# Sweep starts of a float32 gate/up kernel: the rest features in a tile of their own, the first unit's copies ahead of them, and two blocks' loads and a store in another order

### What is the reference?

```python
def _L0_cond_ref(u, length, log_dt, C, log_A_real, A_imag, D):
    mask = (jnp.arange(Lq) < length[:, None]).astype(u.dtype)
    kernel = _get_kernel(log_dt, C, log_A_real, A_imag, Lq)   # per row, from 64 complex modes
    y = irfft(rfft(u * mask) * rfft(kernel))[..., :Lq] + u * mask * D[:, None]
    return y * mask[:, None, :]

def _L1_cond_ref(x, W_gate, W_up, W_down, A_gate, B_gate, A_up, B_up, A_down, B_down, lora_indices, layer_idx):
    gate = lora_add(einsum('bnh,fh->bnf', x, W_gate), x, A_gate, B_gate)
    up = lora_add(einsum('bnh,fh->bnf', x, W_up), x, A_up, B_up)
    return lora_add(einsum('bnf,hf->bnh', silu(gate) * up, W_down), silu(gate) * up, A_down, B_down)

x = x + _L0_cond_ref(...)
x = x + _L1_cond_ref(...)
```

### Which lines change?

The rest features get one tile, `rsg`, over `up1` instead of over `gq` and `up0`: group A in partitions 0 to 63, group B in 64 to 127. `c1` no longer waits for their stores; `c2` of a sweep's second block, which writes `up1`, does. `c1` of a sweep's first block stands ahead of `rest_parts` on ACT, and `d` ahead of `rest_act` on DVE. At the end of sweep one, `sums_out(19)` and the load of x B12 stand ahead of `store(19)` on SP, and unit u3 of block 20 stands ahead of `silu(19)` on ACT and of `mul(19)` and `act_sums(19)` on DVE.

```diff
-        rsg = [place(f"rsg{i}", ST + 4 * KB * i, [2, T]) for i in range(2)]
+        rsg = place("rsg", SPARE, [2, T])
...
+        def rest_rows(i):
+            return slice(i * FR, (i + 1) * FR)
...
             def second():
-                wait_lo("u3", FT - 1)
-                sp.wait_ge(s_swst, 16 * (piece(FT - 2) + 1))
-                x_again("B12")
                 wait_lo("lora", FT - 1)
...
                     x_again("B22")
+                    sums_out(n - 1)
                     sp.wait_ge(s_p, prod(FT - 1, "P1"))
                     x_again("B11")
+                    wait_lo("u3", FT - 1)
+                    sp.wait_ge(s_swst, 16 * (piece(FT - 2) + 1))
+                    x_again("B12")
                 if n % FT:
                     store(n - 1)
-                    sums_out(n - 1)
+                    if n != FT - 1:
+                        sums_out(n - 1)
...
             def rest_parts(u, x):
                 i = GRP[x]
                 act.wait_ge(s_p, pro(u, 7 + i))
-                function(rsg[i][0:FR, 0, :], ps[6 + i][0:FR, :], ACT.Silu).then_inc(s_rest, 1)
-                copy(rsg[i][0:FR, 1, :], ps[6 + i][FR:P, :]).then_inc(s_rest, 1)
+                act.wait_ge(s_tlo, 6 * (u + 1))
+                function(rsg[rest_rows(i), 0, :], ps[6 + i][0:FR, :], ACT.Silu).then_inc(s_rest, 1)
+                copy(rsg[rest_rows(i), 1, :], ps[6 + i][FR:P, :]).then_inc(s_rest, 1)
...
             def c1(n):
                 act.wait_ge(s_p, prod(n, "P5"))
                 if n % FT == 0:
-                    for r in range(2):
-                        act.wait_ge(s_rst[r], 16 * (u + 1))
                     act.wait_ge(s_tlo, 6 * (u + 1))
                     act.wait_ge(s_p, pro(u, 8))
...
             x_hi(0, "T4")
+            c1(0)
             rest_parts(0, "A")
...
                 x_hi(1, "T4")
+                c1(FT)
                 rest_parts(1, "A")
...
             for n in range(N):
+                if n == FT - 1:
+                    w_hi("u3", n)
                 if n % FT:
                     silu(n - 1)
-                w_hi("u3", n)
+                if n != FT - 1:
+                    w_hi("u3", n)
...
-                    c1(n)
+                    if n % FT:
+                        c1(n)
...
             def c2(n):
+                if f == 1:
+                    for r in range(2):
+                        dve.wait_ge(s_rst[r], 16 * (u + 1))
...
             x_lo(0, "T4")
+            d(0)
             rest_act(0, "A")
...
                 x_lo(1, "T4")
+                d(FT)
                 rest_act(1, "A")
...
+                if n == FT - 1:
+                    w_lo("u3", n)
                 if n % FT:
                     mul(n - 1)
                     if (n - 1) % FT % 2:
                         act_sums(n - 1)
-                w_lo("u3", n)
+                if n != FT - 1:
+                    w_lo("u3", n)
...
-                    d(n)
+                    if n % FT:
+                        d(n)
```

More of the change, by code:

```diff
@@ L717, in rest_store @@
                 sp.wait_ge(s_ract, 2 * u + i + 1)
-                sp.dma_start(acts_d[2 * u + i, FT, 0:FR], rsg[i][0:FR, 0, :]).then_inc(s_rst[i], 16)
+                sp.dma_start(acts_d[2 * u + i, FT, 0:FR], rsg[rest_rows(i), 0, :]).then_inc(s_rst[i], 16)
             def wait_lo(*key):
@@ L1881, in rest_act @@
                 dve.wait_ge(s_rest, 2 * (2 * u + i + 1))
-                V.tensor_tensor(rsg[i][0:FR, 0, :], rsg[i][0:FR, 0, :], rsg[i][0:FR, 1, :],
-                                ALU.mult).then_inc(s_ract, 1)
+                rows = rest_rows(i)
+                V.tensor_tensor(rsg[rows, 0, :], rsg[rows, 0, :], rsg[rows, 1, :], ALU.mult).then_inc(s_ract, 1)
             def d(n):
```

### What does the profiler show before the change?

One profiled execution on the slowest core, in us unless ns is written; L12 is line 12 of the kernel. 1 busy time (PEld: TensorE's weight loads), 2 busy tenths in 40 slices (PEclk: granted clock), 3 DMA queues, 4 the chain that ended last, 5 costly groups with the idle time before them and its releaser, 6 DMA issues.

```text
span 1700.3 us, 21976 instructions
## 1 busy us (share of the span) xinstructions
PE 1593.6 (94%) x8064; PEld 1361.3 (80%) x8064; DVE 1130.5 (66%) x1604; ACT 630.9 (37%) x828; POOL 245.8 (14%) x377
## 2 busy tenths in 40 slices
PE   2988979999999999879999999999899999999997
PEld 2988868888888888768888888887787877788886
DVE  6544586667777776777777777776666566666564
ACT  2211343333333333453333333334454344454341
POOL 6100021433542000000000000000112011212111
PEclk9999989999999999989999999999999999999999
DMA  8999654887787445525555555546687589688583
GB/s 310 364 331 329 222 176 156 242 238 209 204 199 211 151 153 188 171 71 177 176 179 176 177 176 174 175 142 250 229 291 252 179 269 322 224 291 271 161 281 118
DMA packets 206508, 366.23 MB, mean 215 GB/s; under 512 B 30434, under 2 KB 94754, under 8 KB 205858
## 3 DMA queue, kind: packets, MB, share of 16 engines
q1 hardware_dynamic: 174146, 296.60, 53.5%
q0 software_dynamic: 30080, 67.98, 13.3%
q10 hardware_dynamic: 2176, 0.26, 0.1%
HBM read 284.97 MB, written 113.54 MB: 234 GB/s over the span
## 4 chain that ended last, share of the span: by engine, by line
PE 45%; DMA 4%; DVE 3%; SPq 2%; issue 1%; POOL 1%; ACT 0%; DVEq 0%; ACTq 0%
PE ps L1034 45%; DMA rraw<-wd_sums 1%; SPq L861 1%; DVE alo L1766 1%; DVE res L1978 1%; DMA res<-y_first 1%; DMA y_first<-res 1%; DMA rraw<-wd 1%; DVE rlo L1766 0%; DMA out<-res 0%; POOL res L986 0%; POOL out L993 0%; POOL y_first L993 0%; ACT rhi L1272 0%; DMA act_sums<-gq 0%
## 5 line engine op out<-in xcount | busy, mean ns | idle before, releaser
L1034 PE MATMUL ps<-xhi,whi 128*128 128x512 f32 (+1 forms) x1080 | 421.4, 390 | 38.1 <-ACT cc L1272 19.6
L1034 PE MATMUL ps<-xlo,whi 128*128 128x512 f32 (+1 forms) x1080 | 419.9, 389 | 0.0
L1034 PE MATMUL ps<-xhi,wlo 128*128 128x512 f32 (+1 forms) x1080 | 418.6, 388 | 0.0
L1034 PE MATMUL ps<-ahi,rhi 128*128 128x512 f32 (+1 forms) x760 | 269.4, 366 | 10.3 <-ACT cc L1272 3.5
L1034 PEld LDWEIGHTS ps<-xhi,whi 128*128 128x128 f32 x1080 | 206.2, 191 | 80.2 <-DVE gq L1892 11.9
L1034 PE MATMUL ps<-alo,rhi 128*128 128x512 f32 (+1 forms) x760 | 269.5, 365 | 0.0
L1034 PEld LDWEIGHTS ps<-xhi,wlo 128*128 128x128 f32 x1080 | 206.0, 191 | 41.5
L1034 PEld LDWEIGHTS ps<-xlo,whi 128*128 128x128 f32 x1080 | 206.3, 191 | 37.2
L1034 PE MATMUL ps<-ahi,rlo 128*128 128x512 f32 x560 | 220.2, 393 | 0.0
L1272 ACT ACTIVATE rhi<-rraw 128x640 fp32r<-128x640 f32 (+2 forms) x168 | 109.3, 663 | 182.1 <-DMA rraw<-wd_sums 93.6
L1034 PEld LDWEIGHTS ps<-ahi,rhi 128*128 128x128 f32 x760 | 144.9, 191 | 35.0 <-issue 12.6
(11 more groups left out here) (183 smaller groups left out, 2223.5 us busy)
## 6 DMA issues: line engine op xcount, KB each, us to landing
raw<-wgu SPq DMA_DIRECT2D x84, 512.0 KB, 5.4
tt<-k_pad SPq DMA_DIRECT2D x64, 512.0 KB, 8.4
araw<-act_sums SPq DMA_DIRECT2D x104, 256.0 KB, 6.4
loraw<-bgu_sel SPq DMA_DIRECT2D x84, 256.0 KB, 5.3
act_keep<-up SPq DMA_DIRECT2D x42, 512.0 KB, 3.8
araw<-act_keep SPq DMA_DIRECT2D x78, 256.0 KB, 5.1
res<-y_first POOLq DMA_DIRECT2D x64, 256.0 KB, 4.9
rraw<-wd_sums SPq DMA_DIRECT2D x48, 320.0 KB, 3.7
```

Of the source, the lines that this page charges most:

```text
L1034: return nc.tensor.matmul(out, w, x, start=start, stop=stop, skip_group_check=True)
```

### How fast was the old version?

| what | value |
|---|---|
| median of three runs | 1710.28 us (1706.05 to 1713.11) |
| the profiled execution's own time | 1701.93 us |
| its span | 1700.3 us |
| PE busy | 1593.6 us (94%) |
| DVE busy | 1130.5 us (66%) |
| ACT busy | 630.9 us (37%) |
| DMA moved | 366.23 MB, mean 215 GB/s |

### What did the forecast say?

PE, busy 94% of the span, was taken as the bound, its longest wait being for `cc`. Gains of 11.2, 2.5 and 8.2 us sum to 21.9; 1710.28 - 21.9 = 1688.4 us, range 1680 to 1698.

### Faster or slower?

The edit saved 1.0% of the run time.

The changed kernel takes **1689.16 us** (median of four runs, 1684.75 to 1693.15). The kernel before, timed beside it, takes 1708.59 us (1706.05 to 1713.11). The ratio is 0.990 with a 95% interval of 0.9873 to 0.9927: faster by 0.7 to 1.3%, 12.5 to 21.7 us.

A forecast was written before the change was run, and what follows sets the result against it.

The forecast's parts named there:

- Part one: Start of sweep one: `c1` and `d` ahead of the rest features let P6 and P3 start sooner; gain 11.2 us.
- the rival in which P3 waits: Both sweep starts: P3 waits instead of P6, two microseconds more at each, 17.9 us left, 1692.4 us; chance 0.12.
- Part two: Start of sweep two: the same reordering of `c1` and `d`, P3 at 745.85 instead of 754.07; gain 8.2 us.
- Part three: Block 20: B12 and the sums' store go out sooner, u3 moves ahead, sweep two starts earlier; gain 2.5 us.
- The 11 us that the forecast put on B21's landing: Block 20: B21, issued near 678.3, lands by 689.3 and is copied by 691.2, before DVE wants it at 691.5.
- P4 of block 20: Block 20: the `gq` store behind B12 lands in 8.0 us, `d` starts at 684.7, PE stalls 3.4 us before P4.
- the wait of about 1 us forecast there: Start of sweep two: PE's wait goes down from 6.87 us to near 1 us.
- the one for `wlo`: After sweep two's start: PE waits longer for `wlo`, near 4 us where it idled 1.60 before.
- B12's move: Block 20, SP: B12 goes out at 675.9 instead of 683.18, ahead of `store(19)`; T1 at 687.0 instead of 688.41.
- The step that failed: Sweep one's start: block 1's units and SP's loads have time in hand and cost nothing; 0 in the sum.
- Block 1's own units have 2.5 us and more: Sweep one's start: the weight units for block 1 have at least 2.5 us in hand, so no cost was counted.
- their users come a block later, 21 us: SP at sweep one's start: loads behind `rest_act` come 11 us nearer their users, which are a block away; no cost.

The follow-up runs named there:

- starts alone: The changed kernel with block 20's order as in the kernel before, leaving the change at the two sweep starts; 1687.19 us, ratio 0.990 to the kernel before.
- the later first gather: The changed kernel with POOL's first sixteen gathers of sweep one started at P1 of block 1 instead of block 0; median 1683.33 us, ratio 0.9867.
- block 20 alone: The kernel before with only block 20's new order (`sums_out(19)` and x B12 ahead of `store(19)`, u3 earlier); 1701.47 us, ratio 0.9988.
- gathers one block on: The changed kernel with POOL's six later gathers (two of adapters, four of down weights) each started one block later; ratio 0.9927 to the kernel before.

### Why was the prediction right, and where it was wrong?

**Total.** 1688.4 us forecast, 1689.16 measured, and the sign and the 1680 to 1698 hold. The nearness is partly luck: 21.6 us were won where 21.9 were forecast, but about 6 us were given back where none was. The ratio allows 12.5 to 21.7 us and so fits 21.6 - 5.7 = 15.9 with room on both sides; when the changed kernel was run again the medians were 16.1 us apart.

**Part one, 11.2 forecast, 11.05 measured** (the 55.72 of before, from which it is taken, was 56.71 in another trace of the same order). P6 starts 0.77 us behind the end of P7's last pass (forecast 0.9), at the full clock as chosen, 1.00 where it was 0.50:

```profile
241.80:244.70 2.90, 2.90 (x12) 2.07 (x12) 2.90 (x3) 2.84 (x4) 1.59 (x3) 1.00 0.67 195
```

P3 finds its weights, by 0.7 us where 0.4 was forecast, so the rival in which P3 waits fell.

**Part two, 8.2 forecast, 7.9 measured.** P6 waits 2.27 us for u2's low part (forecast 2.4; 1.14 when run again, with P3 of sweep two no sooner), and the clock held, window 731.80 to 735.00:

```profile
731.80:735.00 3.20, 2.99 (x12) 2.11 (x12) 3.20 (x3) 2.44 (x4) 0.00 (x0) 1.00 0.00 0
```

**Part three, 2.5 forecast, 2.65 measured** (1.5 on the kernel before), with most steps about right. Add 4.54 us to a time of after, since B22 went out so much sooner (663.80 against 668.34): the sums' store 669.5 (forecast 669.6), `d` 684.8 (684.7), T1 687.1 (687.0). B12 went out at 674.4, sooner than 675.9, as its gate landed in 4.8 and not 6.3 us; but the `gq` store behind it took 9.0 us and not 8.0, and the two errors cancel.

The Trainium skill ("DMA: Bandwidth & Descriptors", section "Queues, rings and completion order") has a semaphore land only behind earlier writes of the same DMA engine. The rows agree in direction and give it a size: 7.3 us before, 8.0 with B12 behind the store, 9.0 with it ahead. They don't tell this rule from a store that merely shares the DMA engines with the megabyte, for which the same order of numbers would be expected. The 11 us that the forecast put on B21's landing had no row behind them; it took 10.0.

P4 of block 20 waited 3.55 us, forecast 3.4. The forecast missed that the clock then falls: the window from 683.5, two microseconds behind that wait, has 0.52, the lower of the two levels (1.2 GHz):

```profile
683.50:686.00 2.50, 2.50 (x8) 1.96 (x7) 2.40 (x2) 1.67 (x1) 0.00 (x0) 0.52 0.78 254
```

From P3 of block 19 to that of block 20 the trace has 5.4 us over 21.02, 1.9 more than the wait. This cost nothing, as DVE sets the pace behind it: block 20 ended at 690.16, 0.7 us behind the end of B21's low part (687.14 + 2.28 = 689.42), so the wait of about 1 us forecast there is absent, and the one for `wlo` is 3.30 (forecast near 4). Where the part was wrong is in what wins: B12's move, the piece costed step by step, is worth 0.0.

**The step that failed** is the one that costed block 1 and SP's loads at nothing: "Block 1's own units have 2.5 us and more" and "their users come a block later, 21 us". It named that SP's loads come nearer to their users by 11 us, and then counted only the users' own block. The pair's load has a user on DVE one block sooner than its products: the first sum, which stands in DVE's order ahead of block 1's `mul`, P3's and lora's low parts. With loads of 8.4 and 10.1 us beside POOL's gathers it idled DVE 2.78 us and PE 1.64 (3.06 when run again). The `sw` loads have a user as near: DVE idled 1.12 us for them, and 3.38 when run again. The term, 0 in the sum, measured 5.7 in the profiled pair, 6.1 when the changed kernel was run again and 9.5 with the starts alone (12.91 and 16.23 less 6.77), and once, with B12 behind the store, nothing (6.52). In block 4 it is not the wait alone: PE waited 2.89 us and then ran at the lower level for a part of the block, 4.9 us in all (clock 0.65 from 336.0 to 338.5):

```profile
336.00:338.50 2.50, 2.50 (x9) 1.99 (x8) 0.52 (x1) 0.00 (x0) 0.00 (x0) 0.65 1.04 322
```

The forecast had no case for it: the rival in which P3 waits, 4 us for both starts together, came near its size, at another place.

**What stays open.** How much of the give-back falls in block 1 and how much in block 4 varies from one execution to the next (1.9 and 4.9; 4.9 and 1.5; 6.5 and 1.6). That the later first gather cures block 4 too is likely, and by which way isn't shown: block 4 had 0.0 in all five traces with it, the kernel before's among them, and 0.65 to 5.05 in seven of the eight with all gathers in their old places; the eighth (B12 behind the store) had 0.0 as well. It also isn't separated how much of the pair's landing the gathers' own traffic takes and how much the stores beside it.

### What carries over to other kernels?

When a wait of 10 us is removed, every user behind it comes 10 us sooner, but a load that was sent while the engine waited doesn't: here it was asked for at 247.43 before and at 249.31 after, while DVE was ready for it at 257.57 instead of 263.86. The wait had been hiding a slow landing. So look, past the stage that was mended, for each load in flight there: its first user in the engine's order (not the product that needs it), and what else fills the DMA engines then. Bulk gathers that nothing waits for soon can be released a few per block; here the ratio went from 0.9900 to 0.9823 by it, three quarters of what the change itself brought, and it showed in PE's waits, not in the mean GB/s.

### What did the runs show of the hardware?

**The same work behind the last P3 took 517.8 to 525.8 us** over fourteen profiled executions, without tie to any edit (before 520.2, after 523.4, the changed kernel again 523.3, starts alone 518.6, block 20 alone 523.1). That is as large as the spread of the changed kernel's four runs (8.4 us), and larger than part three. What makes it vary wasn't tried. A change of 2 or 3 us could be measured only by distances between two marks on PE, which for the first stretch repeat within 0.07 us over the ten executions with the changed order there (44.61 to 44.68). With the order of before, where PE waits for a store to land, they don't repeat so well (55.72 and 56.71).

**The clock doesn't fall at once.** Behind the wait of 3.55 us the first passes came 0.23 to 0.34 us apart before the lower level was seen, 0.43 us apart. A block that waits 3.55 us so loses 5.4. The length of the wait alone doesn't tell whether it falls: behind waits of 0.77, 1.64 and 2.27 us in the changed kernel the clock stayed at 1.00, and behind one of 2.02 us (466.43, gathers one block on) it was 0.57 from 468.5 to 471.

**A 512 KB load of the same shape landed in 5.3, 6.9 and 9.3 us** (median of the span; of the two of pair 2 with the gathers later; of the same two beside POOL's gathers). Before the change the slow landing (10.0 us for the second) ended no wait in the trace, since its user came 5.9 us later.
